# Two parts instead of three for q and k, two heads at once on TensorE, and later weight transfers for the first experts

## The edit

q, k and the norms are split into two float32r parts (one copy and one subtraction on VectorE, no copy on ScalarE) and stored in float32. A head's operand has 52 rows: three products of parts, and the norms with ones. Two heads lie in one tile, at partitions 0 and 64, and a unit of work is two heads x 128 rows x 512 columns: two matmuls, one in each half of the array's rows, into the two halves of one PSUM buffer, and one exponential of 128x1024. The half of the columns becomes the outer loop. The probabilities have three buffers of four heads by 512 columns. The loops over groups are written out. The weights of experts 0 and 1 (two transfers of 1 MB each) are no longer issued at B's start, but one transfer each behind the operand loads for groups 3, 4, 5 and 6.

```diff
-KQ = 6 * HD + 6
+KQ = 3 * HD + 4
+PAIRS = HG // 2
...
-    q_dram = nc.dram_tensor("q_parts", (3, B * E, T), BF16, kind="Internal").ap()
-    k_dram = nc.dram_tensor("k_parts", (3, B * E, T), BF16, kind="Internal").ap()
-    n_dram = nc.dram_tensor("norm_parts", (3, 2, B * H, T), BF16, kind="Internal").ap()
+    q_dram = nc.dram_tensor("q_parts", (2, B * E, T), F32, kind="Internal").ap()
+    k_dram = nc.dram_tensor("k_parts", (2, B * E, T), F32, kind="Internal").ap()
+    n_dram = nc.dram_tensor("norm_parts", (2, 2, B * H, T), F32, kind="Internal").ap()
...
-            def split(u):
-
-                dve.wait_ge(part1_ok, u + 1)
-                link(v.tensor_tensor(rest, scaled[:, u % 2], part_of(u, 0), ALU.subtract))
+            def split(kind, b, i):
+
+                u = (b * 2 + (kind == "k")) * CT + i
+                dve.wait_ge(scaled_ok, u + 1)
                 if u >= 4:
                     dve.wait_ge(stored[u % 4], 16 * (u // 4))
-                link(v.tensor_copy(part_of(u, 1), rest))
-                v.tensor_tensor(part_of(u, 2), rest, part_of(u, 1), ALU.subtract).then_inc(split_ok, 1)
+                v.tensor_copy(part_of(u, 0), scaled[:, u % 2]).then_inc(part1_ok, 1)
+                dve.wait_ge(part1_ok, u + 1)
+                v.tensor_tensor(part_of(u, 1), scaled[:, u % 2], part_of(u, 0).bitcast(F32), ALU.subtract).then_inc(split_ok, 1)
                 dve.wait_ge(split_ok, u + 1)
 
             def split_norms(b):
-                dve.wait_ge(nrm_ok, 2 * (b + 1))
-                if b:
-                    dve.wait_ge(nstored, 16 * 4 * b)
-                link(v.tensor_tensor(rest, norms, nparts[:, 0, :], ALU.subtract))
-                link(v.tensor_copy(nparts[:, 1, :], rest))
-                v.tensor_tensor(nparts[:, 2, :], rest, nparts[:, 1, :], ALU.subtract).then_inc(nsplit_ok, 1)
-                dve.wait_ge(nsplit_ok, b + 1)
+                dve.wait_ge(nrm_ok, b + 1)
+                v.tensor_tensor(nparts[:, 1, :], buf(("n", b, 0)), nparts[:, 0, :].bitcast(F32), ALU.subtract).then_inc(nsplit_ok, 1)
...
-                a(squares[:, 2 * (kind == "k") + i], src, ACT.Square, bias=bias).then_inc(sq_ok, 1)
                 if u >= 2:
                     act.wait_ge(split_ok, u - 1)
                 if kind == "q":
                     a(scaled[:, u % 2], src, ACT.Identity, bias=BQ2[:, i:i + 1], scale=R2).then_inc(scaled_ok, 1)
                 else:
                     a(scaled[:, u % 2], src, ACT.Identity, bias=bias).then_inc(scaled_ok, 1)
-                act.wait_ge(scaled_ok, u + 1)
-                if u >= 4:
-                    act.wait_ge(stored[u % 4], 16 * (u // 4))
-                a(part_of(u, 0), scaled[:, u % 2], ACT.Copy).then_inc(part1_ok, 1)
+                if b:
+                    act.wait_ge(full, step["n", b - 1, 0] + 1)
+                a(squares[:, 2 * (kind == "k") + i], src, ACT.Square, bias=bias).then_inc(sq_ok, 1)
...
-    for dst in (qa[96:99], ka[99:102]):
-        sp.dma_start(dst, g.ones_bf[:, :].unsqueeze(1).to_broadcast([3, HG, T])).then_inc(g.ones_ok[i], 16)
+    for a in range(2):
+        for dst in (qa[64 * a + 50:64 * a + 52], ka[64 * a + 48:64 * a + 50]):
+            sp.dma_start(dst.bitcast(F32), g.ones_f[:, :].unsqueeze(1).to_broadcast([2, PAIRS, T])).then_inc(g.ones_ok[i], 16)
 
 
 def load_operands(sp, g, grp, qa, ka, loaded):
 
-    rows = lambda d, j: d[j, bass.ds(grp * (HG * HD), HG * HD), :].rearrange("(h d) t -> d h t", d=HD)
-    for r, j in enumerate((0, 1, 2, 0, 1, 0)):
-        sp.dma_start(qa[r * HD:(r + 1) * HD, :, :], rows(g.q_dram, j)).then_inc(loaded, 16)
-    for r, j in enumerate((0, 0, 0, 1, 1, 2)):
-        sp.dma_start(ka[r * HD:(r + 1) * HD, :, :], rows(g.k_dram, j)).then_inc(loaded, 16)
-    for kk, dst in ((0, qa[99:102]), (1, ka[96:99])):
-        sp.dma_start(dst, g.n_dram[:, kk, bass.ds(grp * HG, HG), :]).then_inc(loaded, 16)
+    for a in range(2):
+        rows = lambda d, j: d[j, grp * (HG * HD):(grp + 1) * (HG * HD), :].rearrange("(c a d) t -> a d c t", a=2, d=HD)[a]
+        for dst, src, parts in ((qa, g.q_dram, (0, 0, 1)), (ka, g.k_dram, (0, 1, 0))):
+            for r, j in enumerate(parts):
+                sp.dma_start(dst[64 * a + r * HD:64 * a + (r + 1) * HD, :, :].bitcast(F32), rows(src, j)).then_inc(loaded, 16)
+        for kk, dst in ((0, qa[64 * a + 48:64 * a + 50]), (1, ka[64 * a + 50:64 * a + 52])):
+            src = g.n_dram[:, kk, grp * HG:(grp + 1) * HG, :].rearrange("j (c a) t -> a j c t", a=2)[a]
+            sp.dma_start(dst.bitcast(F32), src).then_inc(loaded, 16)
...
-    probs = sbuf(s, "probs", [P, 2, HG, T])
+    probs = sbuf(s, "probs", [P, 3, HG, T // 2])
...
-        for i in range(2):
-            load_expert(sp, g, i, i)
...
-            with sp.Fori(0, NG // 2 - 1) as gg:
-                sp.wait_ge(pv, gg * (2 * PIECES) + (PV0 + PIECES))
-                load(gg * 2 + 2, 0)
-                store_group(sp, g, gg, 0)
-                sp.wait_ge(pv, gg * (2 * PIECES) + (PV0 + 2 * PIECES))
-                load(gg * 2 + 3, 1)
-                store_group(sp, g, gg, 1)
-            store_group(sp, g, NG // 2 - 1, 0)
-
+            for grp in range(NG - 1):
+                if grp + 2 < NG:
+                    sp.wait_ge(pv, 2 * BT * (grp + 1))
+                    load(grp + 2)
+                if 1 <= grp <= 4:
+                    load_expert_half(sp, g, (grp - 1) // 2, (grp - 1) % 2)
+                store_group(sp, g, grp)
...
-            with act.Fori(0, NG // 2) as gg:
-                for i in range(2):
-                    base, pieces = gg * (2 * STEPS) + i * STEPS, gg * (2 * PIECES) + i * PIECES
-                    for n in range(STEPS):
-                        t, h = n // HG, n % HG
-                        act.wait_ge(scored, base + (n + 1))
-                        if h == 0:
-                            act.wait_ge(pv, pieces + (PV0 + 2 * t - 2))
-                        nc.scalar.activation(probs[:, t % 2, h, :], sc[n % 3][:, :], ACT.Exp).then_inc(exped, 1)
+            for n in range(UNITS):
+                t2, pair = n // PAIRS, n % PAIRS
+                act.wait_ge(scored, n + 1)
+                if pair == 0 and t2 >= 3:
+                    act.wait_ge(pv, t2 - 2)
+                nc.scalar.activation(probs[:, t2 % 3, 2 * pair:2 * pair + 2, :].rearrange("p a t -> p (a t)"), sc[n % 3][:, :],
+                                     ACT.Exp).then_inc(exped, 1)
 
         @block.tensor
         def _(pe):
-            def scores(i, n):
-                t, h = n // HG, n % HG
-                for half in range(2):
-                    last = nc.tensor.matmul(sc[n % 3][:, 512 * half:512 * half + 512], qa[i][:, h, t * P:(t + 1) * P],
-                                            ka[i][:, h, 512 * half:512 * half + 512], start=True, stop=True)
+            def scores(n):
+                grp, half, t, pair = unit_of(n)
+                i = grp % 2
+                if n % (4 * BT) == 0:
+                    if grp < 2:
+                        pe.wait_ge(ones_ok[i], 64)
+                    pe.wait_ge(loaded[i], LOADS * (grp // 2 + 1))
+                for a in range(2):
+                    last = nc.tensor.matmul(sc[n % 3][:, 512 * a:512 * a + 512],
+                                            qa[i][64 * a:64 * a + KQ, pair, t * P:(t + 1) * P],
+                                            ka[i][64 * a:64 * a + KQ, pair, 512 * half:512 * half + 512], start=True, stop=True)
                 last.then_inc(scored, 1)
 
-            def values(i, t, half):
-
+            def values(t2):
+                grp, half, t, _ = unit_of(PAIRS * t2)
                 for h in range(HG):
-                    last = nc.tensor.matmul(acc[32 * h:32 * h + 32, 512 * half:512 * half + 512],
-                                            vg[i][:, t, HD * h:HD * h + 32], probs[:, t % 2, h, 512 * half:512 * half + 512],
-                                            start=(t == 0), stop=(t == BT - 1), skip_group_check=True)
+                    last = nc.tensor.matmul(acc[32 * h:32 * h + 32, half, :], vg[grp % 2][:, t, HD * h:HD * h + 32],
+                                            probs[:, t2 % 3, h, :], start=(t == 0), stop=(t == BT - 1), skip_group_check=True)
                 last.then_inc(pv, 1)
 
-            def group(grp, i, loads):
-
-
-                for n in range(STEPS):
-                    pe.wait_ge(exped, grp * STEPS + (n + 1))
-                    if n + 3 < STEPS:
-                        scores(i, n + 3)
-                    elif loads is not None and n + 3 > STEPS:
-                        if n + 2 == STEPS:
-                            if grp is FIRST:
-                                pe.wait_ge(ones_ok[1], 32)
-                            pe.wait_ge(loaded[1 - i], loads * LOADS)
-                        scores(1 - i, n + 2 - STEPS)
-                        if n + 1 == STEPS:
-                            scores(1 - i, 2)
-                    if n in (HG - 1, HG + 1):
```

(130 more changed lines are left out.)

2 lines of the change are left out of this document (removed).

## The program it belongs to

```python
qn = jnp.sum(q * q, axis=-1)
kn = jnp.sum(k * k, axis=-1)
dot = jnp.einsum('bhid,bhjd->bhij', k, q)
dist2 = kn[..., :, None] + qn[..., None, :] - 2.0 * dot
Kmat = jnp.exp(-dist2 * r_sigma)
out = jnp.einsum('bhij,bhjd->bhid', Kmat, v)
```

## Where the time went without the edit

| what | value |
|---|---|
| time before, median of 3 runs | 730.98 us (729.86 to 731.52) |
| the profiled execution, its time | 731.01 us |
| its span | 729.3 us |
| PE, ACT, DVE busy over the span | 630.0, 458.1, 290.2 us |

### Profiler output for the unedited kernel

The page is one execution under the profiler, slowest core; times in us unless marked ns, Lnnn a source line. Parts: engine busy times, 40 slices in busy tenths (PEclk is TensorE's granted clock), DMA queues, the critical chain, the costliest instruction groups (busy, mean ns, idle before and its releaser), DMA issues. The chain is left out here.

```text
span 729.3 us, 9158 instructions
## 1 busy us (share of the span) xinstructions
PE 630.0 (86%) x3168; PEld 334.0 (46%) x3168; DVE 290.2 (40%) x625; ACT 458.1 (63%) x576; POOL 144.7 (20%) x126
## 2 busy tenths in 40 slices
PE   5999798929999999999999986561199999999992
PEld 1435474512222222222222265461188888888882
DVE  3399858820000000000000058886045656565531
ACT  2343345829998999999999823210167767776651
POOL 5300000000090000000000105667403123321333
PEclk9999999969999999999999999655589999999997
DMA  8340004687896461816430020201394546652222
GB/s 270 112 152 0 1 0 161 130 208 110 173 301 105 67 98 23 121 31 90 68 54 15 8 65 30 88 23 35 116 218 132 159 80 152 153 148 48 30 29 29
DMA packets 48223, 69.88 MB, mean 96 GB/s; under 512 B 6713, under 2 KB 32477, under 8 KB 48142
## 3 DMA queue, kind: packets, MB, share of 16 engines
q1 hardware_dynamic: 38510, 55.57, 32.7%
q0 software_dynamic: 9680, 13.89, 10.0%
HBM read 42.36 MB, written 24.12 MB: 91 GB/s over the span
## 5 line engine op out<-in xcount | busy, mean ns | idle before, releaser
L737 ACT ACTIVATE probs<-scores 128x1024 f32<-128x1024 f32 x256 | 241.3, 1031 | 25.6 <-PE scores L744 17.9
L751 PE MATMUL acc<-probs,vg 128*32 128x512 f32 x1024 | 136.2, 604 | 0.5 <-ACT probs L737 0.5
L721 DVE COPY ost<-acc 128x512 f32<-128x512 f32 x16 | 11.1, 692 | 245.7 <-PE acc L751 245.7
L1317 PE MATMUL ps_h<-xp,w1p 128*128 128x512 f32 x384 | 100.2, 401 | 2.4 <-DVE xp L1189 2.4
L1326 PE MATMUL ps_y<-w2p,hp 128*128 128x512 f32 x256 | 92.7, 396 | 0.8 <-DVE hp L1209 0.8
L1178 POOL DMA_INDIRECT out_rows<-ye,tok x32 | 52.3, 1633 | 145.5 <-DVE ye L1222 138.2
L744 PE MATMUL scores<-group_operands 102*128 102x512 bf16 x256 | 68.2, 391 | 14.7 <-PEq L232 12.9
L1317 PEld LDWEIGHTS ps_h<-xp,w1p 128*128 128x128 f32 x384 | 69.8, 192 | 17.3 <-DVE xp L1189 2.8
L1209 DVE TENSOR_TENSOR hp<-stage,hp 128x512 fp32r<-128x512 f32 x64 | 44.3, 693 | 79.3 <-ACT hp L1258 79.3
L1328 PE MATMUL ps_y<-w2p,hp 128*128 128x256 f32 x256 | 71.9, 281 | 0.0
L1252 ACT ACTIVATE stage<-ps_h 128x512 f32<-128x512 f32 x64 | 38.2, 597 | 52.0 <-PE ps_h L1317 52.0
(11 more groups left out here) (182 smaller groups left out, 762.1 us busy)
## 6 DMA issues: line engine op xcount, KB each, us to landing
raw<-in_w SPq DMA_DIRECT2D x16, 1024.0 KB, 7.5
slot_rows<-xin POOLq DMA_DIRECT2D x8, 520.0 KB, 7.4
xin<-slot_rows SPq DMA_DIRECT2D x8, 520.0 KB, 4.3
q_parts<-xT_sb SPq DMA_DIRECT2D x4, 768.0 KB, 3.5
k_parts<-somaT SPq DMA_DIRECT2D x4, 768.0 KB, 7.9
group_operands<-q_parts SPq DMA_DIRECT2D x24, 128.0 KB
group_operands<-k_parts SPq DMA_DIRECT2D x24, 128.0 KB
qa<-q_parts SPq DMA_DIRECT2D x24, 128.0 KB
```

Of the source, the lines that this page charges most:

```text
L721: v.tensor_copy(ost[i][:, hs], acc[:, hs]).then_inc(evac, 1)
L737: nc.scalar.activation(probs[:, t % 2, h, :], sc[n % 3][:, :], ACT.Exp).then_inc(exped, 1)
L751: last = nc.tensor.matmul(acc[32 * h:32 * h + 32, 512 * half:512 * half + 512], vg[i][:, t, HD * h:HD * h + 32], probs[:, t % 2, h, 512 * ...
L1317: last = nc.tensor.matmul(ps_h[:, n % 2, :], w1p[e % 2][:, u, k, f * P:(f + 1) * P], xp[e % 2][:, w, k * CAP:(k + 1) * CAP], start=(m == 0 ...
```

## On the chip

The edit saved 2.3% of the run time.

The changed kernel takes 714.13 us (median of 4 runs, 712.07 to 715.15) against 730.98 us; the ratio is 0.9768, with a 95% interval from 0.974 to 0.9796. That is 16.9 us or 2.3% less. The profiled execution has 715.14 us and a span of 713.4 us.

A forecast was written before the change was run, and what follows sets the result against it. The prediction took TensorE to set the attention's pace before the change and ScalarE alone after it. From 731 us it took 11 for the attention and 3 for the block ahead, giving 717 us, range 709 to 724.

The forecast's parts named there:

- The attention: Attention stage: 11 us less, from 11.2 us of ScalarE idle time less perhaps one, plus 1 us at the end.
- that cap: Attention: the gain can't exceed ScalarE's idle time of 11.2 us, as its 256 exponentials of 1024 columns stay.
- The 1 us that the forecast put at the end of the stage: End of the attention: 1 us less, as fewer products with v follow the last exponential.
- The scores of two units: Attention, TensorE: side-by-side scores of two steps fall from 1.0 to about 0.5 us, so TensorE needs 1.5 us.
- The block ahead of the attention: Its end: 3 us less (0 to 7 possible); stores issued 3 to 4 us earlier, larger size giving one or two back.
- The weights of the first experts: Experts' weight transfers: hidden wherever issued; moving them only helps group 2's operands, a wait already in the 11.2 us.
- The strongest way to a slower kernel: Attention: TensorE, with gaps, gets the lower clock; a quarter of the stage so gives about 750 us; chance of slower 0.05.

## Looking back

### Why the prediction was right in its total and not in its terms

The main cause of the measured 16.9 us is that the score matmuls of two heads run side by side in the two row halves: TensorE's need for two units (a unit is one exponential of 128x1024 and its scores) falls to 1.66 us, below ScalarE's 1.83, and ScalarE then runs almost without a pause (249 exponentials in 228.35 us). The number that shows it: with the same float32r operands but serial scores over all rows, at the full clock, the kernel took 750.27 us, 36 us more, and ScalarE waited for scores again. The forecast named this cause, and 717 us lies close to the measured 714.13 us. That closeness is in part luck, as three of its terms were off, in different directions.

The attention was to gain 11 us, capped by ScalarE's idle time of 11.2 us in the stage. It gained 17.9. The step that failed is that cap. It took 0.943 us (busy time by count) for ScalarE's pace, but back-to-back exponentials overlap: one alone lasts 1.03 us and neighbours start 0.913 us apart. Each of the pauses, one behind every four, cost its 0.16 us and also the overlap of about 0.11 us. So the pace without pauses is 0.917 us, against 0.983 us with them, and the right cap is about 256 x (0.983 - 0.917) = 16.9 us; the stretch of the exponentials got 16.8 us shorter (252.9 to 236.0 us). The 1 us that the forecast put at the end of the stage measured 0.8 us (ScalarE's idle time there 2.33 us against 3.11). The Trainium skill says in "ScalarE: Activation LUTs", section "What ACT_TABLE_LOAD costs", that back-to-back ACTIVATEs overlap by about 93 ns; the traces here show 0.11 to 0.12 us.

The scores of two units were to fall from 1.0 to 0.5 us, from the pair of 64-row matmuls that showed twice the throughput. They fell to 0.67 us where TensorE was catching up. With the products with v that left 0.17 us of slack for every two units (1.83 - 1.66), where 0.39 were forecast (1.89 - 1.5), and it was still enough. The row halves gave 1.7 times the throughput of the serial form (1.13 us for four serial float32r scores, 0.67 for four in pairs), and the serial form was itself slower than the bf16 one before (0.28 against 0.24 us each). The weight loads of the float32r operands take 183 ns against 97 ns of the bf16 ones; what exactly makes the pair 0.33 us long wasn't isolated. The Trainium skill's "TensorE: Matmul & The Clock Gate", section "Part 3: Packing small matmuls — row/col tiling", says that matmuls in different row groups run concurrently; 36 us between the changed kernel and its serial form bear that out.

The block ahead of the attention was to give 3 us: its last stores were to be issued 3 to 4 us earlier, and their larger size was to take one or two back. In the traces it gave none: 160.45 against 159.92 us for the first score matmul. With the changed kernel's code for this block left as it is, three other traces show 157.5, 157.6 and 159.9 us, so a gain of up to 2.4 us is possible. Both terms were mis-sized. The stores were issued 2.5 us earlier (142.13 against 144.61 us). From there to the first score matmul it took 18.3 us against 15.3 before. With 2 MB fewer to store in the second batch the kernel took 708.82 us, 5.3 us less; the change adds 1 MB to the same stores (1 MB each in place of 768 KB), so an estimate from that is 2.6 us, not one or two. The earlier issue and the larger stores cancel.

The weights of the first experts were said to stay hidden wherever they are issued, with only a wait inside the 11.2 us to be gained. For the kernel before that holds: issued late there, they changed its 730.26 us to 729.49 us. For the faster attention it doesn't: issued early, they held up the operands of group 2, TensorE waited 10.83 us, and the kernel took 724.25 us. The total was not hurt, since the change moves them, but the reason given was wrong: once the attention is fast, their later issue is worth 10 us of the 17, not 2. So the scores side by side and the later weights are both needed for the 16.9 us, and their shares can't be added up.

The strongest way to a slower kernel was a lower granted clock for part of the attention. It didn't come: the clock was at its lower level only for the first 8 us of the attention and 1.00 from 168 us on. But how near it lay is seen in the variant with both heads in the same 52 rows, where the clock stayed at 0.50 throughout and the kernel took 971 us.

### What to carry to other kernels

To see how much an engine can gain when its waits go, don't add up its idle time: take the shortest distance between the starts of two neighbouring instructions of the kind, times their count, and compare it with the stretch; here idle time said 11 us, the starts said about 17, and 16.8 were measured. When a stage gets faster, look again at every transfer that was just in time for it: here a wait of 1.6 us became one of 10.8. Where every compute engine is through and the DMA engines still run, an earlier issue helps only as far as the bytes allow (2 MB fewer gave about 5 us here), and a format with fewer parts can still be one with more bytes.

### What the hardware showed unasked

TensorE can stay at the lower clock though its records leave no gap. With serial scores on 52 rows the engine stood idle for 13.85 us, began at a granted clock of 0.50, and stayed there for all of the attention, with 100.00 us busy in each 100 us. With serial scores on 116 rows, after an idle time of 16.22 us, the clock was at 0.65 between 166 and 168 us and at 1.00 from then on; with two heads of 52 rows side by side it was 0.53 there, and 1.00 from 168 us on. What in the operands decides it was not isolated: the two variants differ in the rows used and in the data. The Trainium skill ("TensorE: Matmul & The Clock Gate", section "Part 1: The HAM clock gate (the "warmup" mystery)") says that the clock is set by how busy the engine has been recently. Here the records show TensorE busy without a gap for all of the attention and the clock stayed at 0.50, and the measurement decides.

The record of an instruction on ScalarE is stretched where the engine never waits: 1.64 us for an exponential that starts every 0.917 us. In the kernel before, with a pause behind every four, each record is 1.03 us long, those in the middle of a row too.

The DMA engines can show as fully busy at very different rates: in the changed kernel they moved 123 GB/s at 144 to 146 us and 426 GB/s at 152 to 154 us.
